# Batch 0's start: the second half row issued ahead of x's fourth piece, and ScalarE's casts regrouped around y

**Profiler page.** The page is one execution under the profiler, slowest core; times in us unless marked ns, Lnnn a source line. Parts: engine busy times, 40 slices in busy tenths (PEclk is TensorE's granted clock), DMA queues, the critical chain, the costliest instruction groups (busy, mean ns, idle before and its releaser), DMA issues.

```text
span 400.4 us, 7305 instructions
## 1 busy us (share of the span) xinstructions
PE 394.6 (99%) x2670; PEld 370.9 (93%) x2670; DVE 295.8 (74%) x745; ACT 178.9 (45%) x381; POOL 7.2 (2%) x17
## 2 busy tenths in 40 slices
PE   7999999999999999999999999999999999999996
PEld 3999998899988999889998999989998899988996
DVE  2799999898958784777758786687765877658733
ACT  3868834637234361435514364253632535234320
POOL 0041000000000000000000000000000000000000
PEclk9999999999999999999999999999999999999999
DMA  7998004753057320683116830367304753056002
GB/s 223 396 379 295 28 0 124 247 158 105 2 161 262 117 95 9 194 280 113 38 47 190 290 105 2 85 207 235 106 2 122 246 160 106 2 159 210 0 2 105
DMA packets 32003, 56.08 MB, mean 140 GB/s; under 512 B 3680, under 2 KB 8672, under 8 KB 31968
## 3 DMA queue, kind: packets, MB, share of 16 engines
q1 hardware_dynamic: 31536, 54.84, 41.9%
q10 hardware_dynamic: 432, 0.79, 0.6%
HBM read 47.22 MB, written 8.39 MB: 139 GB/s over the span
## 4 chain that ended last, share of the span: by engine, by line
PE 96%; DMA 1%; SPq 1%; DVE 0%; issue 0%; ACT 0%
PE ps L978 39%; PE ps L902 26%; PE ps L904 15%; PE ps L914 6%; PE ps L934 6%; PE ps L899 2%; PE ps L900 2%; DMA a_raw<-w_adapt 1%; PE ps L921 0%; SPq L261 0%; SPq L314 0%; DVE out_sb L730 0%; DVE a_hl L563 0%; ACT a_hl L396 0%; SPq L286 0%
## 5 line engine op out<-in xcount | busy, mean ns | idle before, releaser
L902 PE MATMUL ps<-x_hl,a_hl 128*128 128x512 f32 x448 | 155.6, 393 | 0.0
L904 PE MATMUL ps<-x_hl,a_hl 128*128 128x256 f32 x464 | 128.8, 278 | 0.0
L902 PEld LDWEIGHTS ps<-x_hl,a_hl 128*128 128x128 f32 x448 | 84.0, 187 | 19.0
L978 PE MATMUL ps<-w_hl,s_hl 128*128 128x290 f32 x672 | 93.5, 297 | 0.0
L978 PEld LDWEIGHTS ps<-w_hl,s_hl 128*128 128x128 f32 x672 | 91.2, 189 | 0.0
L563 DVE TENSOR_TENSOR a_hl<-a_raw,a_hl 128x512 fp32r<-128x512 f32 x116 | 77.6, 686 | 17.7 <-ACT a_hl L396 17.7
L904 PEld LDWEIGHTS ps<-x_hl,a_hl 128*128 128x128 f32 x464 | 87.3, 188 | 0.0
L396 ACT CAST a_hl<-a_raw 128x512 fp32r<-128x512 f32 x116 | 68.9, 618 | 8.7 <-DMA a_raw<-w_adapt 7.9
L978 PE MATMUL ps<-w_hl,y_hl 128*128 128x290 f32 x504 | 70.7, 298 | 0.0
L978 PEld LDWEIGHTS ps<-w_hl,y_hl 128*128 128x128 f32 x504 | 68.3, 189 | 0.3
L583 DVE TENSOR_TENSOR x_raw<-ps,x_raw 128x256 f32<-128x256 f32 x56 | 23.7, 422 | 27.2 <-PE ps L904 24.7
(11 more groups left out here) (74 smaller groups left out, 313.8 us busy)
## 6 DMA issues: line engine op xcount, KB each, us to landing
a_raw<-w_adapt SPq DMA_DIRECT2D x117, 256.0 KB, 3.1
x_raw<-xT SPq DMA_DIRECT2D x29, 256.0 KB, 4.0
out<-out_sb SPq DMA_DIRECT2D x14, 384.0 KB, 3.6
early_raw<-w_adapt SPq DMA_DIRECT2D x10, 256.0 KB, 6.1
w_raw<-w_res SPq DMA_DIRECT2D x8, 290.0 KB, 6.1
out<-out_sb SPq DMA_DIRECT2D x16, 128.0 KB, 3.9
w_raw<-w_res SPq DMA_DIRECT2D x8, 162.0 KB, 6.1
w_raw<-w_res SPq DMA_DIRECT2D x8, 128.0 KB, 6.8
```

What stands on the lines that cost most here:

```text
L902: nc.tensor.matmul(bank, a_h, x_hl[:, k, :, :].rearrange("p h n -> p (h n)"), start=(k == 0), stop=False)
L904: last = nc.tensor.matmul(bank[:, 0:TOK], a_l, x_hl[:, k, 0, :], start=False, stop=(k == K - 1))
L978: last = nc.tensor.matmul(ps[:, bank + run, 0:Q], y[:, yl, k, :], w_hl[op][:, k, h, run * Q:(run + 1) * Q], start=(start and k == 0 and i ...
```

**Timings so far.**

| what | value |
|---|---|
| time, median of 3 runs | 402.05 us (402.0 to 402.16) |
| the profiled execution's own time | 402.14 us |
| its span in the trace | 400.4 us |
| TensorE (matmul) busy | 394.6 us, 99% |
| VectorE busy | 295.8 us, 74% |
| ScalarE busy | 178.9 us, 45% |
| chain that ended last | PE 96%, DMA 1%, SyncE's queue 1% |
| TensorE clock granted | 9 tenths or more in all 40 slices |

**Computes.**

```python
def _L0_cond_ref(x, weight, adapter_ids):
    w = weight[adapter_ids]
    return jnp.einsum('bij,bkj->bik', x, w)

def _L1_cond_ref(x, language_ids, W, Wr, A, B):
    base = jnp.einsum('btd,od->bto', x, W)
    logits = jnp.einsum('btd,ed->bte', x, Wr)
    logits = logits + bias[:, None, :]          # 5.0 at the batch's language
    topw, topi = jax.lax.top_k(logits, 2)
    weights = jax.nn.softmax(topw, axis=-1)
    gates = jnp.sum(jax.nn.one_hot(topi, E) * weights[..., None], axis=-2)
    h = jnp.einsum('btd,erd->bter', x, A)
    lora_out = jnp.einsum('bter,bte,eor->bto', h, gates, B)
    return base + 2.0 * lora_out

x = x + _L0_cond_ref(x, L0_cond_weight, itok_B_1_14)
x = x + _L1_cond_ref(x, itok_B_0_7, L1_cond_W, L1_cond_Wr, L1_cond_A, L1_cond_B)
```

**Patch.** SyncE issues half row 1 of batch 0 ahead of x's fourth piece, and no longer behind it. ScalarE casts half rows 2 to 9 before the loop over output rows, where it cast 2 to 10. In the loop, at output row o, it casts half row 2o+10, then the high half of y's row o, then half row 2o+11, where it cast half rows 2o+11 and 2o+12 and then y. What is computed, and every other instruction, stays.

```diff
             for i in range(2):
                 at = slice(i * HK // 2, (i + 1) * HK // 2)
                 sp.dma_start(a_raw[:, 0, 1, at], w_adapt[a_id, 0, :, at]).then_inc(first_in[i], 16)
+            load_a(0, a_id, 1)
             load_first_x(sp, XP - 1)
-            for m in range(1, 2 * OT):
+            for m in range(2, 2 * OT):
                 load_a(0, a_id, m)
...
                     if b == 0:
-                        for m in (2 * o + RING + 5, 2 * o + RING + 6):
-                            if m < 2 * OT:
-                                high_a(b, m)
+                        m = 2 * o + RING + 4
+                        if m < 2 * OT:
+                            high_a(b, m)
                         high_y(b, o)
+                        if m < 2 * OT:
+                            high_a(b, m + 1)
                         if o >= 2:
                             high_w(o - 2)
...
             for i in range(XP):
                 high_x(0, i)
-            for m in range(ASIS, RING + 5):
+            for m in range(ASIS, RING + 4):
                 high_a(0, m)
```

**Forecast.** Past the first microseconds the prediction took TensorE as the bound, busy 394.6 of 400.4 us. No gain and a possibly later fourth piece summed to 0 to +0.3 us, giving 402.1 us, range 401.5 to 402.8.

**Effect.** Run time stayed within half a per cent, up by 0.16%.

The changed kernel takes 402.57 us in the median of 21 executions (401.47 to 405.15), the kernel before 402.0 us beside it (401.43 to 402.33). The ratio is 1.0016 with an interval of 1.0009 to 1.0024: a small loss, clear of noise. The low end is the same; what is new is the upper part, where 11 of 21 executions lie over 402.5 us and none of the kernel before.

A forecast was written before the change was run, and what follows sets the result against it.

The forecast's parts named there:

- The sum behind it: Whole kernel: gain 0, a fourth piece some tenths later costs just as much; together 0 to +0.3 us.
- where the change acts: Start of TensorE's unbroken run, row 1 at 11.38: the casts pay only by an earlier start, cost only by a gap.
- the regrouped casts pay nothing: Behind the fourth piece: y's first cast about 0.6 us earlier, VectorE's idle 1.25 us ahead of 17.66 shrinks, nothing waits.
- the earlier half row 1 gains nothing: Row 0: TensorE's 1.33 us pause shrinks, but it stops again for the fourth piece; row 0's end did not hold row 1.
- should land at 9.98 as before: Ahead of row 1: half row 2 stays the fourth transfer of its queue, so its landing stays at 9.98.
- just trade places: SyncE's queue: fourth piece lands near 9.3, cast ends near 9.93, subtraction near 10.64, just ahead of half row 2.
- the way to the slower side: Ahead of row 1: late fourth piece blocks both in-order engines, run starts 0.9 us later, 403.0 us; slower given 0.11.

**Why the prediction was right in its class and too small in its size.**

The prediction was no change, 402.1 us, with 401.5 to 402.8 as its range; the kernel took 402.57 us against 402.0, ratio 1.0016 (1.0009 to 1.0024). At a threshold of 2% that is no change, and it lies in the range. The sum behind it, 0 to +0.3 us, was too small: measured were +0.57 us, nearly twice its upper end.

**The main cause.** With the changed issue order half row 2, on which TensorE's unbroken run begins with row 1, lands later in part of the executions. In the profiled execution of the changed kernel it landed at 10.58 us, in that of the kernel before at 9.96, and row 1 started at 12.00 instead of 11.38: 0.62 us in both. Row 1 started 1.42 to 1.43 us behind half row 2's landing in nine traces: two with the old order, five with the new one, and two with the new order where half row 2 was cast and subtracted ahead of the fourth piece. Half row 2 landed at 9.80 and 9.96 us with the old order, at 9.54 to 11.20 in the seven traces with the new one.

That the order carries the loss, and not the regrouped casts, is shown by the times. With the order changed alone, one comparison showed no loss (401.92 us against 401.9) and another 403.46 us against 401.88, ratio 1.004; with the casts regrouped alone, in the first of these two comparisons, the kernel took 401.91 us against 401.9. The time varies from one execution to the next as the landing does: of 68 executions with the new order (changed kernel or order alone) 34 took over 402.5 us, of 96 of the kernel before 4.

**Right: where the change acts, and that the regrouped casts pay nothing.** That TensorE was busy without a break behind row 1's start, so that only that start counts, held in every trace: span less start was 388.8 to 389.3 us, but for the one where the clock fell. y's first subtraction on VectorE came 0.9 us earlier (16.76 against 17.66), and no wait of TensorE changed by it.

**Right: that the earlier half row 1 gains nothing.** TensorE's pause between row 0's halves became a pause before its last quarter, 0.4 us in the changed kernel's trace, and a wait of 0.9 us for VectorE before row 1. Work that ends earlier ahead of a wait only lengthens the wait.

**Mis-sized: the step that half row 2 "should land at 9.98 as before".** The prediction let the fourth piece and half row 1 just trade places, which put the fourth piece at 9.3, half row 1's old landing, and left half row 2 where it was. 9.3 and 9.98 were one reading each of quantities that move. With the new order the fourth piece landed at 8.84, 9.21, 9.28, 9.29, 9.62, 9.91 and 10.52, three of them within 0.1 us of 9.3 and three well past it, and half row 2, which is issued next, came 0.63 to 0.73 us behind it each time. So the step holds in the middle of these traces and misses the late ones.

**Right in size, wrong in its path: the way to the slower side.** The prediction named a late fourth piece as its strongest way to the slower side, 403.0 us at a landing one microsecond late, but held it to be rare, and it had the fourth piece's cast and subtraction hold up half row 2 on two in-order engines. The size is borne out: in the trace with the fourth piece 1.2 us late, at 10.52, row 1 started 1.24 us late, at 12.62. The path is not: in all five traces of the changed kernel and of the order alone half row 2's cast started within 0.03 us of its landing: the fourth piece's cast of 0.62 us was just over. The lists held up half row 2 only where the fourth piece was issued behind it: with the fourth piece moved back by yet another place, half row 2 landed at 8.14 us, the fourth piece at 10.89, half row 2's cast waited until 11.42, and the kernel took 405.27 us, ratio 1.0091. The changed kernel's median stayed inside the range in all three comparisons (402.57, 402.43 and 402.54 us), but in part by luck: the sum had no term for the spread of the landings, and with the order alone the median was 403.46 us in one of two.

The Trainium skill bears on this: its page "DMA: Bandwidth & Descriptors", in "Queues, rings and completion order", says that each DMA engine takes a queue's descriptors in ring order. The traces agree as far as they go: half row 2 landed 0.69 to 0.70 us behind half row 1 in the two traces of the old order, and 0.63 to 0.73 us behind the fourth piece in the seven of the new one. The fourth piece itself landed later with each place further back in SyncE's queue: 7.91 to 8.02, then 8.84 to 10.52, then 10.89 in one trace. This order does not explain the loss, since half row 2 stands behind the same transfers in the old order and in the new one.

**Left out: TensorE's clock.** The sum had no term for it. The median's loss is not of this kind: the execution at 402.57 us had a mean clock of 1.0. It makes the far end of the tail. In one trace of the new order, with pauses of 1.02 and 0.95 us ahead of row 1 and 1.1 us of work between them, the granted clock was 0.50 from 14 to 16 us, 1.2 of 2.4 GHz; matmuls started 0.21 us apart where they start 0.12 apart at full clock, and some 1.5 us were lost. Of the 68 executions with the new order 13 had a mean clock of 0.996 or less, at 403.79 to 405.81 us, and every execution above 403.9 us is among them; only one of the 13 was traced, so that the others lost their clock at the same place is not shown. Of the 75 executions of the kernel before whose clock was recorded none had. The Trainium skill, on its page "TensorE: Matmul & The Clock Gate", Part 1, says that the gate has two states only, half rate and full rate; the stretches that lie wholly on one side, 0.50 and 1.00, agree.

**Open.** Why half row 2 lands late in part of the executions with the new order. It was issued at 4.71 to 4.84 us in all nine traces and behind the same transfers, of which two had changed places. What varied was the fourth piece, which landed 1.3 to 3.6 us behind half row 1 in the new order; what makes it vary was not tried. Casting and subtracting half row 2 ahead of the fourth piece should gain next to nothing by the traces. Measured were 402.28 us, beside 402.54 us of the changed kernel, with overlapping intervals (1.0 to 1.0029 and 1.0012 to 1.0051), which neither shows a gain nor rules out a small one.

**What to carry to other kernels.**

Where an unbroken run starts on a transfer's landing, ask what a new issue order does to that transfer too, and not only to the two that change places. Hold the landings against the spread over executions, not against one trace: a reading that "just fits" can be a loss in part of the executions. Where two late inputs could each explain a late start, compare both with the start in every trace, in those above all where the order of their use was turned round; the chain that ended last names only the later of the two, be it by hundredths. Before moving a load earlier, ask whether the wait that it shortens is the last one before the unbroken run; if another input ends that wait, the move can only delay something else. A median that moves little over a longer tail, with the low end unchanged, points to an input that is sometimes late, and the granted clock of each execution tells whether the pauses cost more than themselves.

**What the runs showed of the hardware that was not expected.**

A transfer of 256 KB (x's fourth piece) issued at the same place of SyncE's list, at 4.11 to 4.22 us, landed anywhere from 4.7 to 6.3 us after its issue in the five traces of the changed kernel and of the order alone (4.15 to 8.84, 4.15 to 9.21, 4.15 to 9.29, 4.11 to 9.91, 4.22 to 10.52). The transfer of the same size issued next (half row 2) landed 0.63 to 0.73 us behind it in each of them. And TensorE's clock could fall to half after pauses of about a microsecond each, with a little work in between; in another execution with much the same pauses (1.49 and 0.85 us, with the fourth piece one place later still) it did not fall.
